# Six graph layers in one kernel: x transposed by block-wise loads and VectorE block transposes instead of TensorE

**Trace summary.** The page is one execution under the profiler, slowest core; times in us unless marked ns, Lnnn a source line. Parts: engine busy times, 40 slices in busy tenths (PEclk is TensorE's granted clock), DMA queues, the critical chain, the costliest instruction groups (busy, mean ns, idle before and its releaser), DMA issues. The chain is left out here.

```text
span 3182.7 us, 75526 instructions
## 1 busy us (share of the span) xinstructions
PE 3016.2 (95%) x22592; PEld 2937.7 (92%) x22592; DVE 2213.9 (70%) x6921; ACT 1802.5 (57%) x4952; POOL 1956.3 (61%) x2914
## 2 busy tenths in 40 slices
PE   8999995999999997999996999996999997999998
PEld 8999994999999987999996999996999997999997
DVE  6777774777777774666664777775666665777776
ACT  5555554877887773444442555553555554555555
POOL 4666664788888883555563666664444444566665
PEclk9999997999999998999998999998999998999999
DMA  4332222222222212222212332322221121222222
GB/s 158 90 91 88 88 80 67 62 62 66 66 63 60 66 44 78 67 66 63 67 51 83 97 92 91 94 85 73 64 63 60 61 63 61 80 88 87 88 91 65
DMA packets 205726, 241.12 MB, mean 76 GB/s; under 512 B 22850, under 2 KB 203074, under 8 KB 205506
## 3 DMA queue, kind: packets, MB, share of 16 engines
q1 hardware_dynamic: 205636, 239.99, 24.6%
HBM read 164.40 MB, written 75.50 MB: 75 GB/s over the span
## 5 line engine op out<-in xcount | busy, mean ns | idle before, releaser
L241 PE MATMUL bank<-w_hi,xTh 128*128 128x384 f32 x2304 | 777.4, 337 | 0.0
L242 PE MATMUL bank<-w_lo,xTh 128*128 128x384 f32 x2304 | 776.6, 337 | 0.0
L243 PE MATMUL bank<-w_hi,xTl 128*128 128x384 f32 x2304 | 774.8, 336 | 0.0
L241 PE MATMUL bank<-xTh,w_hi 128*128 128x256 f32 x1728 | 502.4, 291 | 2.1 <-DVE xTl L1133 1.2
L243 PE MATMUL bank<-xTh,w_lo 128*128 128x256 f32 x1728 | 491.6, 284 | 0.0
L242 PE MATMUL bank<-xTl,w_hi 128*128 128x256 f32 x1728 | 491.5, 284 | 0.0
L241 PEld LDWEIGHTS bank<-w_hi,xTh 128*128 128x128 f32 x2304 | 436.4, 189 | 0.0
L242 PEld LDWEIGHTS bank<-w_lo,xTh 128*128 128x128 f32 x2304 | 434.3, 188 | 0.0
L243 PEld LDWEIGHTS bank<-w_hi,xTl 128*128 128x128 f32 x2304 | 434.0, 188 | 0.0
L1054 ACT ACTIVATE e<-a,hs 128x128 f32<-128x128 f32 x768 | 298.0, 393 | 114.1 <-DVE hs L1147 114.1
L241 PEld LDWEIGHTS bank<-xTh,w_hi 128*128 128x128 f32 x1728 | 334.3, 193 | 2.9 <-DVE xTl L1133 2.5
(11 more groups left out here) (166 smaller groups left out, 8286.9 us busy)
## 6 DMA issues: line engine op xcount, KB each, us to landing
x<-scratch SPq DMA_DIRECT2D x320, 192.0 KB, 2.4
scratch<-o SPq DMA_DIRECT2D x192, 192.0 KB, 1.9
res<-scratch SPq DMA_DIRECT2D x192, 192.0 KB, 2.4
adj<-adj SPq DMA_DIRECT2D x384, 64.0 KB, 2.0
scratch<-y SPq DMA_DIRECT2D x128, 192.0 KB, 1.9
x<-x SPq DMA_DIRECT2D x64, 192.0 KB, 2.5
res<-x SPq DMA_DIRECT2D x64, 192.0 KB, 2.3
out<-o SPq DMA_DIRECT2D x64, 192.0 KB, 1.9
```

The source lines that it names most:

```text
L241: pe.matmul(out, lhs[0], rhs[0], start=first, stop=False)
L242: pe.matmul(out, lhs[0], rhs[1], start=False, stop=False)
L243: return pe.matmul(out, lhs[1], rhs[0], start=False, stop=last)
```

**Starting point.**

| what | value |
|---|---|
| time, median of 3 runs | 3183.91 us (3183.53 to 3184.43) |
| the profiled execution: its own time, its span | 3184.81 us, 3182.7 us |
| PE (TensorE matmul) busy | 3016.2 us, 95% |
| PEld (TensorE weight load) busy | 2937.7 us, 92% |
| DVE (VectorE) busy | 2213.9 us, 70% |
| ACT (ScalarE) busy | 1802.5 us, 57% |
| POOL (GpSimd) busy | 1956.3 us, 61% |
| packets of the main DMA queue | 205636, 239.99 MB, 24.6% of the time of 16 DMA engines |
| granted TensorE clock, mean | 0.974 of full speed |

**Task.**

```python
def di(h, adj, Wl, bl, Ws, bs, Wr, br, g, beta):       # layers 0, 4, 5
    delta = softmax(h @ h.T / sqrt(384)) * adj
    attn = delta / (sum(delta) + 1e-10)
    ctx = triu(attn, 1) @ (h @ Wl.T + bl) + diag(attn)[:, None] * (h @ Ws.T + bs) \
        + tril(attn, -1) @ (h @ Wr.T + br)
    return relu((ctx - mean(ctx)) / sqrt(var(ctx) + 1e-12) * g + beta)

def att(h, adj, Wq, Wk, Wv, bv, Wo, bo):               # layer 1, 12 heads of 32
    a = softmax(q_head @ k_head.T / sqrt(384) + adj)   # q = h Wq.T, k = h Wk.T, v = h Wv.T + bv
    return concat(a @ v_head) @ Wo.T + bo

def ex(h, adj, Wl, Wr, W, b, ga, be):                  # layers 2, 3
    u = (h @ (h @ Wl.T).T / t) * triu(adj) + (h @ (h @ Wr.T).T / t) * triu(adj, 1).T
    d = exp(u) * adj
    z = d / (sum(d) + 1e-10) @ (h @ W.T + b)
    return relu((z - mean(z)) / (std(z) + 1e-3) * ga + be)

x = ln(x + di(x, ...)); x = ln(x + att(x, ...))
x = ln(x + ex(ex(x, ...), ...)); x = ln(x + di(di(x, ...), ...))
```

**Modification.** The loads of x now cut the tile into 32x32 blocks and put block (a, b) of each 128x128 piece where block (b, a) belongs. Four DMAs (one for each group of 32 partitions) do this in place of one. Each contiguous run is 32 floats, 128 bytes, so a tile is 1536 runs of 128 bytes where it was 128 rows of 1536 bytes. One VectorE transpose per graph then turns each 32x32 block and writes xT32 in SBUF. ScalarE makes xTh from xT32, not from PSUM. The remainder xTl is made by GpSimd in the stages `digcn` (layers 0, 4, 5) and `exp_gnn` (2, 3), and by VectorE, as before, in `attention` (1). TensorE's three transposes are gone; in `digcn` so is ScalarE's second copy. Where the PSUM bank had ordered the reuse of a buffer, a wait of ScalarE for an older product takes its place.

```diff
@@ -247,6 +247,16 @@
+
+
+def load_blocks(sp, x, dram, K, c, landed):
+
+
+    graph = tile_of(dram, K, c)
+    blocks = graph.rearrange("(a i) (k b j) -> b i k a j", a=4, b=4, k=KT)
+    for b in range(4):
+        rows = slice(32 * b, 32 * (b + 1))
+        sp.dma_start(x[rows].rearrange("p (k a j) -> p k a j", k=KT, a=4), blocks[b]).then_inc(landed, 16)
...
@@ -298,9 +308,9 @@
                         sp.wait_ge(S(event), T(event, K, c - 4))
                         sp.dma_start(tile_of(dst, K, c - 4), result[:, c % 2]).then_inc(S(f"stored{c % 2}"), 16)
                     if is_live(K, c + 3):
-                        sp.wait_ge(S("xT_ps"), T("xT_ps", K, c + 3 - U))
+                        sp.wait_ge(S("xT32"), T("xT32", K, c + 3 - U))
                         sl = (c + 3) % U
-                        sp.dma_start(x[:, sl], tile_of(x_src, K, c + 3)).then_inc(S(f"loaded{sl}"), 16)
+                        load_blocks(sp, x[:, sl], x_src, K, c + 3, S(f"loaded{sl}"))
                     if is_live(K, c + 2):
...
@@ -352,14 +362,6 @@
                     if is_live(K, c):
                         pe.wait_ge(S("hR_lo"), T("hR_lo", K, c - 1))
                         project(K, bR, 2, c).then_inc(S("hR_ps"), 1)
-                    if is_live(K, c + 1):
-                        pe.wait_ge(S(f"loaded{(c + 1) % U}"), B("loaded", K, c + 1, U, 16))
-                        pe.wait_ge(S("xT_lo"), T("xT_lo", K, c))
-                        pe.wait_ge(S("xT32"), T("xT32", K, c))
-                        for kt in range(KT):
-                            last = pe.transpose(bT[:, kt * N:(kt + 1) * N], x[:, (c + 1) % U, kt * 128:(kt + 1) * 128],
-                                                core.ident[:, :])
-                        last.then_inc(S("xT_ps"), 1)
                     if is_live(K, c):
                         pe.wait_ge(S("self"), T("self", K, c - 1))
                         project(K, bH, 1, c).then_inc(S("self_ps"), 1)
@@ -401,9 +403,9 @@
                         act.wait_ge(S("hR_ps"), T("hR_ps", K, c))
                         act.activation(hR[0][:, c % 2], bR[:, 0:D], ACT.Copy).then_inc(S("hR_hi"), 1)
                     if is_live(K, c + 1):
-                        act.wait_ge(S("xT_ps"), T("xT_ps", K, c + 1))
-                        act.activation(xT[0][:, (c + 1) % 2], bT[:, 0:D], ACT.Copy).then_inc(S("xT_hi"), 1)
-                        act.activation(xT32[:, (c + 1) % 2], bT[:, 0:D], ACT.Copy).then_inc(S("xT32"), 1)
+                        act.wait_ge(S("xT32"), T("xT32", K, c + 1))
+                        act.wait_ge(S("self_ps"), T("self_ps", K, c - 1))
+                        act.activation(xT[0][:, (c + 1) % 2], xT32[:, (c + 1) % 2], ACT.Copy).then_inc(S("xT_hi"), 1)
                     if is_live(K, c - 3) and closing:
...
@@ -439,6 +441,10 @@
                         pool.wait_ge(S("eT_hi"), T("eT_hi", K, c - 1))
                         pool.tensor_tensor(eTs[1][:, :, :], eT[:, :, :], eTs[0][:, :, :].bitcast(fp32),
                                            ALU.subtract).then_inc(S("eT_lo"), 1)
+                    if is_live(K, c + 1):
+                        pool.wait_ge(S("xT_hi"), T("xT_hi", K, c + 1))
+                        pool.tensor_tensor(xT[1][:, (c + 1) % 2], xT32[:, (c + 1) % 2], xT[0][:, (c + 1) % 2].bitcast(fp32),
+                                           ALU.subtract).then_inc(S("xT_lo"), 1)
...
@@ -536,12 +542,13 @@
                         dve.wait_ge(S("hR_hi"), T("hR_hi", K, c))
                         dve.tensor_tensor(hR[1][:, c % 2], bR[:, 0:D], hR[0][:, c % 2].bitcast(fp32),
                                           ALU.subtract).then_inc(S("hR_lo"), 1)
-                    if is_live(K, c + 1):
-                        dve.wait_ge(S("xT32"), T("xT32", K, c + 1))
-                        dve.tensor_tensor(xT[1][:, (c + 1) % 2], bT[:, 0:D], xT[0][:, (c + 1) % 2].bitcast(fp32),
-                                          ALU.subtract).then_inc(S("xT_lo"), 1)
-
-                steps(dve, body, 3)
+                    if is_live(K, c + 2):
+                        dve.wait_ge(S(f"loaded{(c + 2) % U}"), B("loaded", K, c + 2, U, 64))
+                        dve.wait_ge(S("scores"), T("scores", K, c))
+                        dve.wait_ge(S("xT_lo"), T("xT_lo", K, c))
+                        dve.transpose(xT32[:, c % 2].rearrange("p a b -> p (a b)"), x[:, (c + 2) % U]).then_inc(S("xT32"), 1)
+
+                steps(dve, body, 3, head=2)
...
@@ -606,9 +614,9 @@
                         sp.wait_ge(S(event), T(event, K, c - 4))
                         sp.dma_start(tile_of(dst, K, c - 4), result[:, c % 2]).then_inc(S(f"stored{c % 2}"), 16)
                     if is_live(K, c + 4):
-                        sp.wait_ge(S("xT_ps"), T("xT_ps", K, c + 4 - U))
+                        sp.wait_ge(S("xT32"), T("xT32", K, c + 4 - U))
                         sl = (c + 4) % U
-                        sp.dma_start(x[:, sl], tile_of(x_src, K, c + 4)).then_inc(S(f"loaded{sl}"), 16)
+                        load_blocks(sp, x[:, sl], x_src, K, c + 4, S(f"loaded{sl}"))
...
@@ -673,13 +681,6 @@
                         pe.wait_ge(S(f"adjacency{(c + 1) % U}"), B("adjacency", K, c + 1, U, 16))
                         pe.wait_ge(S("adjT"), T("adjT", K, c))
                         pe.transpose(bA[:, 0:N], adj[:, (c + 1) % U], core.ident[:, :]).then_inc(S("adjT_ps"), 1)
-                    if is_live(K, c + 3):
-                        pe.wait_ge(S(f"loaded{(c + 3) % U}"), B("loaded", K, c + 3, U, 16))
-                        pe.wait_ge(S("xT_lo"), T("xT_lo", K, c + 2))
-                        for kt in range(KT):
-                            last = pe.transpose(bT[:, kt * N:(kt + 1) * N], x[:, (c + 3) % U, kt * 128:(kt + 1) * 128],
-                                                core.ident[:, :])
-                        last.then_inc(S("xT_ps"), 1)
...
@@ -720,8 +721,9 @@
                         act.wait_ge(S("adjT_ps"), T("adjT_ps", K, c + 1))
                         act.activation(adjT[:, (c + 1) % 2], bA[:, 0:N], ACT.Copy).then_inc(S("adjT"), 1)
                     if is_live(K, c + 3):
-                        act.wait_ge(S("xT_ps"), T("xT_ps", K, c + 3))
-                        act.activation(xT_of(c + 3)[0], tiles(bT), ACT.Copy).then_inc(S("xT_hi"), 1)
+                        act.wait_ge(S("xT32"), T("xT32", K, c + 3))
+                        act.wait_ge(S("u_ps"), T("u_ps", K, c - 1))
+                        act.activation(xT_of(c + 3)[0], xT32[:, :, :], ACT.Copy).then_inc(S("xT_hi"), 1)
                     if is_live(K, c - 3) and closing:
                         act.wait_ge(S("nmr2"), T("nmr2", K, c - 3))
                         act.wait_ge(S(f"stored{(c - 5) % 2}"), B("stored", K, c - 5, 2, 16))
...
@@ -762,7 +764,11 @@
                         pool.tensor_tensor(tt, tt, core.gain[:, gain], ALU.mult).then_inc(S("gained"), 1)
                         pool.wait_ge(S("gained"), T("gained", K, c - 2))
                         pool.tensor_tensor(tt, tt, core.gain[:, gain + 1], ALU.add).then_inc(S("shifted"), 1)
-                steps(pool, body, 3, head=2)
+                    if is_live(K, c + 3):
+                        pool.wait_ge(S("xT_hi"), T("xT_hi", K, c + 3))
+                        pool.tensor_tensor(xT_of(c + 3)[1], xT32[:, :, :], xT_of(c + 3)[0].bitcast(fp32), ALU.subtract)\
+                            .then_inc(S("xT_lo"), 1)
+                steps(pool, body, 3, head=3)
 
             @block.vector
             def _(dve):
...
@@ -854,9 +860,9 @@
                         dve.scalar_tensor_tensor(col(c - 3, NMR2), col(c - 3, AG2), -1.0, col(c - 3, RSTD2), op0=ALU.mult,
                                                  op1=ALU.mult).then_inc(S("nmr2"), 1)
                     if is_live(K, c + 3):
-                        dve.wait_ge(S("xT_hi"), T("xT_hi", K, c + 3))
-                        dve.tensor_tensor(xT_of(c + 3)[1], tiles(bT), xT_of(c + 3)[0].bitcast(fp32), ALU.subtract)\
-                            .then_inc(S("xT_lo"), 1)
+                        dve.wait_ge(S(f"loaded{(c + 3) % U}"), B("loaded", K, c + 3, U, 64))
+                        dve.wait_ge(S("xT_lo"), T("xT_lo", K, c + 2))
+                        dve.transpose(xT32[:, :, :].rearrange("p a b -> p (a b)"), x[:, (c + 3) % U]).then_inc(S("xT32"), 1)
                 steps(dve, body, 3, head=3)
 
...
@@ -927,9 +934,9 @@
                         sp.wait_ge(S("o"), T("o", K, c - 5))
                         sp.dma_start(tile_of(dst, K, c - 5), o[:, (c - 5) % 2]).then_inc(S(f"stored{(c - 5) % 2}"), 16)
                     if is_live(K, c + 4):
-                        sp.wait_ge(S("xT_ps"), T("xT_ps", K, c + 4 - U))
+                        sp.wait_ge(S("xT32"), T("xT32", K, c + 4 - U))
                         sl = (c + 4) % U
-                        sp.dma_start(x[:, sl], tile_of(src, K, c + 4)).then_inc(S(f"loaded{sl}"), 16)
...
@@ -975,8 +982,6 @@
```

(31 more changed lines are left out.)

**Effect.** The kernel now needs 1.2% more time.

The changed kernel takes 3223.44 us (median of 4 runs, 3221.86 to 3223.84) against 3184.17 us for the kernel before (4 runs, 3183.53 to 3185.49). The ratio is 1.0122, 95% interval 1.0104 to 1.0139: the kernel is 39 us slower. The prediction was 3126 us.

The account below looks back on a forecast made before the run. The prediction took TensorE to bound the kernel where the change acts. It summed 3184 - 92 (transposes) + 24 (stage starts) + 10 (tighter engine order) = 3126 us, range 3090 to 3240 us.

Parts of the forecast that it names:

- The gain on TensorE: Removing TensorE's three transposes of each graph was to save 0.24 us, 384 times, 92 us in all.
- Both fit beside steps of 7.2 to 8.3 us: VectorE's block transpose (about 558 ns) and GpSimd's subtraction (about 1.0 us) were to fit within each step.
- tighter order among the engines: Loss allowed for tighter ordering between the engines: 10 us added to the time.
- The DMA term: Loads of x in 128-byte runs: 2.4 to 4.3 us a graph, with the rest staying under 7.2 us.
- strongest rival: Loads of x: runs cost 70 ns each, DMA engines bound the kernel, about 3370 us; slower by over 0.2% had 0.32.
- 25 to 45 ns a run: Loads of x: estimated DMA engine time for each 128-byte run, 96 runs on each of 16 engines a graph.
- the 81 ns of the prediction: DMA loads: engine time for one 1536-byte row, from the difference between steps with and without a residual.
- The starts of stages: Longer loads and the chain over VectorE, ScalarE and GpSimd were to add about 4 us to each of six starts, 24 us.

**Why the prediction was wrong.**

The prediction was 3126 us, faster; the kernel became 39 us slower. The main cause: in `attention` and in the two `exp_gnn` stages the work taken off TensorE was put into chains on VectorE and GpSimd that already held the step, and those stages lost 88 us where 46 us of gain had been counted. By stage the outcome is -53 us in `digcn`, +43 in `attention`, +45 in `exp_gnn`, and +4 at the starts, together +39 us.

- **The gain on TensorE.** The prediction took 0.24 us a graph from the distance between starts, 92 us in all. The gain is real where TensorE holds the step. With the change in `digcn` alone the kernel took 3131.5 us, 53 us faster (ratio 0.9836, 0.982 to 0.9852). The size was a little low: the matmul behind the transposes also took 0.26 us in place of 0.18, so a graph gains 0.32 us there.
- **The step that failed: "Both fit beside steps of 7.2 to 8.3 us", said of the new work on VectorE and on GpSimd.** It rested on busy shares of 49 to 71%, in two windows that lay almost wholly in `digcn`, whose step is in fact 7.4 us. `attention`, with a step of 10.24 us, was not looked at. There VectorE was busy for 311 of 400 us and waited 73 us for GpSimd, in two waits a step (1.41 and 0.46 us), while GpSimd waited for VectorE in turn: together nearly the whole step. In such a loop an added operation fits only where the engine stands idle. The block transpose was put elsewhere; the step became 11.02 us and the stage 43 us longer. Moving it to where VectorE stood idle, with no work changed, brought the step to 10.22 us and the kernel from 3223.4 to 3178.9 us.
- **The same in `exp_gnn`, on GpSimd.** There GpSimd subtracts xTh from xT for the low part xTl (1.0 us). It does so behind the gain and shift of one graph's t (the normalized product) and ahead of the two masks of the adjacency and of sigma (the standard deviation), which the next t and so TensorE wait for. The steps went from 6.99 and 7.07 us to 7.26 and 7.53 in the two stages. With that subtraction cut to 4 of 128 columns they were 6.89 and 7.08 us and the kernel took 3170.8 us, so it is this operation that costs the 45 us. With the masks moved behind sigma the first of the two stages was back at 7.02 us: there it is the order. The second went to 7.84 us; how its loss divides between the order and VectorE operations that take longer beside GpSimd stays open. The 10 us for "tighter order among the engines" was the only term in the sum that could have held all this.
- **The DMA term, which the prediction called the open one and made its strongest rival,** was nothing: with whole rows in place of 128-byte runs the changed kernel took 3220.2 us, 3 us less. The estimate of 25 to 45 ns a run was two to three and a half times too high. The queue's share rose from 24.6% of 16 times 3182.7 us to 31.2% of 16 times 3222.0 us, 3,557 us of engine time; with the 81 ns of the prediction for each of the 49,152 rows that went, the 589,824 runs took 12.8 ns each, and the packets of 128 bytes in the trace took 12.8 ns in the mean.
- **The starts of stages** were put at +24 us. Outside the spans from each stage's first marked instruction to its last, the kernel grew by 4 us. TensorE's own waits there grew by 19 us (87.5 to 106.3), and most of that did not lengthen the kernel.
- **The range.** The measured time lies between 3090 and 3240 us by luck. The one way to be slower that the prediction named, DMA engines that hold the step at about 3370 us, had no part in it.
- The durations of the new operations were right: the block transpose took 567 to 571 ns (predicted about 558), GpSimd's subtraction 1.02 to 1.03 us (about 1.0). They still did not give the time, since what counted here was the place in each engine's order.

A stage can look bound by TensorE and be bound by two things at once. TensorE was busy for all of 700 to 1100 us in `attention` before; after the change it is busy for 359.2 of these 400 us, 9.9 us of each 11.02 us step. So it had 0.3 us a step of its own to give. But nothing came of it even with the transposes off TensorE and the block transpose out of the way in VectorE's idle time: the loop of VectorE and GpSimd still took 10.22 us.

**What to carry to other kernels.**

Before moving work off the busiest engine, follow the receiving engine through one step of each stage that the change touches, with its waits and who it waits for: if its busy time and mutual waits add up to the step, an operation added outside the idle gaps lengthens the step, at any busy share (78% for VectorE in `attention`). Price each stage by itself and put the added operation into the longest idle gap of its engine, checking when its consumer needs it. Where TensorE alone holds the step (`digcn` here), block-wise loads and VectorE block transposes are worth 0.32 us a graph, and the DMA engines have room for the short runs (31.2% busy in place of 24.6%).

**What the runs showed of the hardware.**

- A 128-byte run from DRAM to SBUF took 12.8 ns of a DMA engine (10 GB/s), a row of 1536 bytes about 80 ns (19 GB/s). The Trainium skill, "DMA: Bandwidth & Descriptors", section "Why small descriptors are slow (HBM only)", names a fixed overhead of about 3 cycles for each packet on top of one for each 32 bytes. That makes 7 cycles for 128 bytes, and at the 850 MHz that the page gives for the fabric 8 ns, an estimate from that page; the trace shows half as much again. What grew too is the issue: the four DMAs of a graph take SyncE 2.94 us, where one took 0.33 us. SyncE had the time.
- VectorE and GpSimd slow each other when both work in SBUF. In `attention` VectorE's subtraction for xTl took 547 ns with one input in PSUM, and 898 ns with both in SBUF beside GpSimd's scaling of the attention weights e, which itself went from 831 to 903 ns. (No run shows that subtraction with both inputs in SBUF and GpSimd idle.) In the second `exp_gnn` stage, with GpSimd's masks moved behind sigma, VectorE's y (relu of t plus the residual) took 1.35 us when it started 0.07 us behind GpSimd's xTl, and 0.55 us in the steps where it did not. The Trainium skill, "SBUF — State Buffer", section "Who interferes with whom", says that a VectorE instruction with two inputs in SBUF contends with a GpSimd instruction that reads SBUF, that the ports the two share are an exclusive lock, and that the order of issue decides who blocks. y agrees in the main: 1.01 us of GpSimd less the 0.07 us, and its own 0.55, would be 1.49 us for full blocking, against 1.35. The 898 ns of xTl show a part of that.
- Even an operation on one column is caught: in the same stage and kernel a VectorE operation on 128x1 elements took 0.82 to 0.83 us in every second step and ended within 0.02 us of the GpSimd operation beside it, where it took 0.21 us in the changed kernel.
- VectorE transposes the 32x32 blocks of 128x384 float32 from SBUF to SBUF in 0.57 us, as long as an elementwise pass over the tile.
- A matmul in fp32r that follows plain float32 matmuls took 0.26 us where its neighbours took 0.18 (128x384), also in the kernel after.
